# A graph layer with residual norm on one core: 98 node blocks by count matrix instead of 88, and 157 rounds of gathers about five steps apart instead of 173 rounds four apart

## The chip, the cores and the metric

One Trainium2 chip, one of its cores. The metric is the time of one execution in microseconds; the profile of one further execution is read beside it. Engines: TensorE (PE, its weight loads PEld), VectorE (DVE), ScalarE (ACT), GpSimd (POOL), SyncE (SP, which issues plain transfers).

## What is computed

12500 nodes with 128 features, 400000 edges sorted by destination, two edge types, two weight matrices for messages and one for the node itself.

```python
Xs = X[src]
msg = where(edge_types == 0, Xs @ W_data.T + b_data, Xs @ W_control.T + b_control)
agg = segment_sum(msg, dst, num_segments=12500)
out = relu(agg + (X @ W_self.T + b_self))
x = layernorm(X + out)
```

A message is linear in the source row, so the kernel sums source rows for each destination and type first, and multiplies by the weights after that.

## The kernel before, in words

Nodes are treated in two ways, at the same time.

**Dense nodes**, the first `BLOCKS * 64` (88 blocks, 5632 nodes). For a block of 64 nodes a count matrix is made that says how often each source row goes into each node and type. A block is eight *batches*. For a batch VectorE makes one-hot tables from the sorted keys (`make_onehots`, line 1136, tiles hot_p and hot_q), TensorE multiplies them (`build`, line 648), and ScalarE copies the product out as part of `cnt` (`evacuate`, line 860). One block later the whole block is *applied*: 98 matmuls of 128x385 (`apply`, line 664) multiply the counts with all node rows, held in three bf16 parts in SBUF. An apply is cut into eight pieces of 12 or 13 matmuls. VectorE then *posts* the block (`post`, lines 1210 and 1211): it adds the three parts out of the one PSUM bank `apply_ps` into `sd`. The first piece of the next apply waits for that post (`posted`), since it writes the same bank. TensorE turns the block (`turn_block`, lines 678 and 679), ScalarE takes it into `fin`.

**Gathered nodes**, the rest. Edge tiles from `GATHER_0` on are gathered row by row: GpSimd issues one indirect DMA for 128 edges (line 560). Ten make a *round*. TensorE adds them with small one-hot tables (`gather_sums`, line 630; lines 627 for the first twelve rounds, which are in f32), VectorE brings the parts together (`add_parts`), TensorE turns the result (`turn_sums`, lines 672 and 673), and VectorE adds it into the accumulator (`add_sums`, lines 1177 to 1183), at an address that it reads from a list. There are slots for two rounds: a round's gathers wait until the sums two rounds before are done, and further waits on `built` (the count of finished builds) spread them over the steps. Eight rounds make an epoch, at whose end VectorE moves the accumulator on (`next_epoch`, lines 1200 to 1203).

**Units.** As soon as 128 nodes, or a third of an epoch, are summed, a unit is put out: TensorE turns the input rows (line 692) and multiplies by the weights (`unit_out`, lines 714 to 717), VectorE and ScalarE do relu, residual and norm.

**The order** is fixed by one list of steps, written out for each engine by a loop over `STEPS`. In step s TensorE does, in this order: the sums of a round if s is in `gather_step`, the build of batch s, one job on the PSUM bank `misc` (turn of sums, of a block, of keys, search of starts at line 602, unit), and a piece of an apply. VectorE does, in this order: the post (in steps 16, 24, 32, ...), `add_parts`, `add_sums`, the starts, the unit, the round's one-hot table (`make_hot`, line 1041), the one-hots of batch s + 3, `next_epoch`, further preparation. A step holds one job on `misc` at most; `place` moves a job to the next free step. The block's apply begins at the steps 8, 16, 24, ..., and these are called block boundaries below.

**Start-up.** The keys of the dense edges are worked into a DRAM table in `DKCH` chunks (`prepare_dense_keys`, lines 1053 to 1057), one chunk a step from step 4 on. There is one buffer, `fin`, so that VectorE waits for the write of a chunk before it begins the next. ScalarE's first take of a block uses `fin` as well, and waits for all chunks.

Of the kernel before, what the change touches and what calls it, by code (L numbers as in the profile page):

```python
# [22 lines left out]
WIDE = 512  # L23

BLOCK = 64
BLOCKS = 88
DENSE = BLOCK * BLOCKS
GATHER_0 = 1395
EPOCH = 8
EPOCH_NODES = 4 * 2 * GT * EPOCH  # L30
MARGIN = 64
SPAN = EPOCH_NODES + 2 * MARGIN + WIN
WIN_0 = 4 * GATHER_0 - MARGIN
KEY_TILES = 1441
EW = 64
SLOTS = 20
F32_ROUNDS = 12
# [1 line left out]
AHEAD = 2  # L39
BUILD_AT = 0  # L40
APPLY_AT = BUILD_AT + 8
XB = 7
FIRST_X = 5
DKCH = 11
QUARTER = (0, 0, 0, 1, 1, 2, 2, 2, 3, 3)

Unit = namedtuple("Unit", "n0 r turn out dense buf c0")

# [1 line left out]
def gnn_resnorm(nc, x, src, dst, etype, w_data, b_data, w_ctrl, b_ctrl, w_self, b_self, out):  # L50
    N, _ = x.shape
    E, = src.shape
    TILES = E // P
    GROUPS = (TILES - GATHER_0) // GT
    PAIRS = GROUPS // 2
    EPOCHS = -(-PAIRS // EPOCH)
    BATCHES = BLOCKS * 8
    KGROUPS = -(-BLOCKS // 4)
    XBLOCKS = -(-N // P)
    XCH = XBLOCKS // XB  # L60
    XLAST = N - (XBLOCKS - 1) * P
    KCOLS = KEY_TILES // DKCH
    LISTS = [min(P, GROUPS - b * P) for b in range(-(-GROUPS // P))]
    assert (TILES - GATHER_0) % (2 * GT) == 0 and BLOCKS % 2 == 0 and XBLOCKS % XB == 0 and DENSE > WIN_0
    assert KEY_TILES % DKCH == 0 and SLOTS == AHEAD * 2 * GT

    places = (BATCHES + APPLY_AT) // 4 - (0 if BLOCKS == 86 else 1)
    spare = places - PAIRS
    left_out = {2 * ((places * (2 * i + 1) // (2 * spare)) // 2) + 1 for i in range(spare)}
    gather_step = [4 * j for j in range(places) if j not in left_out][:PAIRS]  # L70
    assert len(gather_step) == PAIRS
    taken = set()

    def place(s):
        while s in taken:
            s += 1
        taken.add(s)
        return s
# [3 lines left out]
    ptr_step = {g: place(8 if g == 1 else 32 * (g - 1)) for g in range(1, KGROUPS)}  # L82
    block_step = [place(APPLY_AT + 8 * k + 10) for k in range(BLOCKS)]
    assert all(b == a + 1 for a, b in zip(gather_step, sum_step))
# [61 lines left out]
    def dkeys_at(s):  # L146
        return s - 3 if 3 < s < DKCH + 3 else None

# [18 lines left out]
    with ctx:  # L167
# [8 lines left out]

        key_dram = nc.dram_tensor("key_dram", [KEY_TILES * P * 3 // (3 * EW), 3 * EW], F32).ap()

# [77 lines left out]
        def region(b0, nb, dt):  # L256
# [122 lines left out]

        E0 = GATHER_0 * P  # L380
        src_g, dst_g, typ_g = (a[E0:E].rearrange("(g e) -> g e", e=L) for a in (src, dst, etype))
        src_k, dst_k, typ_k = (a[0:KEY_TILES * P].rearrange("(c p e) -> c p e", c=DKCH, p=P)
                               for a in (src, dst, etype))
        src_v, dst_v, typ_v = (a.rearrange("(t e) -> t e", e=P) for a in (src, dst, etype))
        key_flat = key_dram.rearrange("r w -> (r w)").rearrange("(c p e) -> c p e", c=DKCH, p=P)
        key0_flat = key0_dram.rearrange("r w -> (r w)").rearrange("(p e) -> p e", p=P)
# [9 lines left out]
        def _(sp):  # L396
# [20 lines left out]
            def load_unit(i, n0, r):  # L417
                sp.dma_start(x_u[0:r, i % 3, :], x[n0:n0 + r, :]).then_inc(xu_loaded[i % 3], 16)
# [9 lines left out]
            def store_dkeys(c):  # L428
                sp.wait_ge(dkeys_ready, c + 1)
                if c == 0:  # L430
                    sp.dma_start(key0_flat, dk_f).then_inc(dkeys_written, 16)
                sp.dma_start(key_flat[c, :, :], dk_f).then_inc(dkeys_written, 16)
# [17 lines left out]
            for c in range(3, XCH):  # L450
# [4 lines left out]
                if c == 5:  # L455
                    sp.wait_ge(win_taken, 1)
                    load_window(1)
                    for i in range(3):
                        load_unit(i, units[i].n0, units[i].r)
            for c in range(1, DKCH):  # L460
                store_dkeys(c)
# [53 lines left out]
        @block.gpsimd  # L515
        def _(pool):
            pool.memset(ident[:, :], 0.0).then_inc(ident_zero, 1)
            pool.iota(part_i[:, 0:1], pattern=[[0, 1]], base=0, channel_multiplier=1).then_inc(iota_done, 1)
            pool.wait_ge(ident_zero, 1)
            pool.affine_select(out=ident[:, :], in_=ident[:, :], compare_op=ALU.not_equal, fill=1.0, base=0,  # L520
                               pattern=[[-1, P]], channel_multiplier=1).then_inc(ident_ready, 1)
            pool.iota(hot_i[:, :], pattern=[[TYPE_STEP, 2], [1, WIN]], base=0, channel_multiplier=0
                      ).then_inc(iota_done, 1)
            pool.iota(low_all, pattern=[[EPOCH_NODES, EPOCHS], [0, 2 * EPOCH]], base=WIN_0,
                      channel_multiplier=0).then_inc(iota_done, 1)
            pool.iota(iota_q[:, :], pattern=[[1, 2 * XBLOCKS]], base=0, channel_multiplier=0
                      ).then_inc(iota_done, 1)
            pool.iota(iota_i[:, :], pattern=[[2, 2], [4, 64], [1, 2]], base=0, channel_multiplier=0
                      ).then_inc(iota_done, 1)

            def gather_keys(g):

                pool.wait_ge(ptr_ready, g + 1)
                if g < 2:
                    pool.wait_ge(dkeys_written, 16 * (DKCH + 1 if g else 2))
                for h in range(2):
                    pool.indirect_dma_start(  # L537
                        out=key_raw[:, h, :], out_offset=None, in_=key_dram if g else key0_dram,
                        in_offset=bass.IndirectOffsetOnAxis(ap=key_at[:, h:h + 1], axis=1),
                    ).then_inc(keys_gathered, 16)  # L540

            pool.wait_ge(rows_ready, 1)
            for ps in range(PAIRS):
                if ps == 0:
                    pool.wait_ge(lists_stored, 2)
                if ps * 2 % P == 0 and ps > 0:
                    pool.wait_ge(lists_stored, 2 * (ps * 2 // P + 1))
                if ps >= AHEAD:
                    pool.wait_ge(rows_used, ps - AHEAD + 1)
                if ps == F32_ROUNDS:  # L550
                    pool.wait_ge(x3_stored, 16 * (XCH + 1))
                for i in range(2 * GT):
                    if ps >= AHEAD and i and QUARTER[i] != QUARTER[i - 1]:
                        n = gather_step[ps - AHEAD] + QUARTER[i]
                        if n < BATCHES:
                            pool.wait_ge(built, 2 * (n + 1))
                    slot = (2 * GT * ps + i) % SLOTS
                    col = (2 * ps + i % 2) * GT + i // 2
                    early = ps < F32_ROUNDS
                    pool.indirect_dma_start(  # L560
                        out=rows_f[:, slot, 0:D] if early else rows[:, slot, 0:ROW],
                        out_offset=None, in_=x if early else x3_dram,
                        in_offset=bass.IndirectOffsetOnAxis(ap=src_t[:, col:col + 1], axis=0),
                    ).then_inc(gathered[slot], 16)
                    if ps == 0 and i == 5:
                        gather_keys(0)
                if ps in key_round:
                    gather_keys(key_round[ps])

            pool.wait_ge(flag_ready, 1)  # L570
            general = pool.value_load(flag[0:1, 0:1], min_val=0, max_val=1)
            with pool.If(general > 0):
                pool.iota(iota_late, pattern=[[1, LW]], base=0, channel_multiplier=0).then_inc(iota_done, 1)
                with pool.Fori(0, TILES) as t:
                    pool.wait_ge(late_loaded, (t + 1) * 48)
                    pool.sem_inc(late_turn, 1)
                    pool.indirect_dma_start(
                        out=late_x, out_offset=None, in_=x,
                        in_offset=bass.IndirectOffsetOnAxis(ap=late_i[:, 0:1], axis=0),
                    ).then_inc(late_gathered, 16)  # L580
# [386 lines left out]
        def _(dve):  # L967
            steps = [0]

            def step(ins):  # L970

                ins.then_inc(dve_step, 1)
                steps[0] += 1
                dve.wait_ge(dve_step, steps[0])
# [115 lines left out]
            def take_starts(g):  # L1090
# [14 lines left out]
                step(last)  # L1105
                written = KEY_TILES * P if g else K * P
                dve.tensor_scalar(key_at[:, :], ptr[:, 3, :], float(written - EW), 3.0, ALU.min, ALU.mult
# [285 lines left out]
```

## Time and profile before

| | us |
|---|---|
| median of 3 runs | 2314.22 (2313.12 to 2315.35) |
| the profiled execution, its own time | 2312.84 |
| span in the profile, first to last instruction | 2311.1 |
| TensorE matmuls busy | 2226.4 |
| GpSimd busy | 1688.9 |
| VectorE busy | 1273.6 |
| ScalarE busy | 1227.2 |

Busy time of an engine is the union of its instructions, averaged over stages with different limits. The chain of waits goes back from the last instruction, at each step to what released it, and so says how long each instruction moved the end. Lines are those of the kernel before; in the changed kernel the code below line 64 stands three lines higher.

### The profile page before, as it was taken

The page shows a single profiled execution, that of the slowest core. Times are in us where ns is not written, and L with a number is a line of the kernel's source. Part 1 is how long each engine was busy: PE and PEld are TensorE (multiplying, and loading weights), DVE is VectorE, ACT ScalarE, POOL GpSimd, SP SyncE. Part 2 cuts the span into 40 slices and gives each one's busy share as a digit, 9 for nine tenths or more (in the row PEclk, how much of TensorE's full clock was granted, in tenths as well). Part 3 has the DMA queues.
Part 4 walks back from the last instruction along what each step waited for, and adds up shares of the span by engine and source line. Part 5 has one row for each costly group of instructions (what it writes and reads, how often), then busy time and mean ns, then how long its engine had stood idle before and what let it go on. Part 6 is the DMA issues. An engine that isn't in the chain of part 4 may idle for free.

```text
span 2311.1 us, 47819 instructions
## 1 busy us (share of the span) xinstructions
PE 2226.4 (96%) x17776; PEld 1288.7 (56%) x17776; DVE 1273.6 (55%) x4037; ACT 1227.2 (53%) x1997; POOL 1688.9 (73%) x1785
## 2 busy tenths in 40 slices
PE   3699999999999999999999999999999999999998
PEld 2356555555555555555555555555555555555555
DVE  8454555555555555556555554555555555555553
ACT  6445555555555555555555555555555555555553
POOL 6567776777777777777777777777777777777772
PEclk9899999999999999999999999999999999999999
DMA  8822332333333333323333332333333332333331
GB/s 218 259 59 74 85 87 77 87 86 89 87 86 86 85 87 88 87 84 88 85 87 88 84 90 83 85 85 87 87 85 89 85 88 84 87 87 84 88 88 36
DMA packets 150382, 211.44 MB, mean 91 GB/s; under 512 B 35299, under 2 KB 120726, under 8 KB 150148
## 3 DMA queue, kind: packets, MB, share of 16 engines
q0 software_dynamic: 83232, 170.57, 26.4%
q1 hardware_dynamic: 54177, 28.15, 4.4%
q10 hardware_dynamic: 12738, 9.60, 1.3%
q8 instruction: 146, 2.39, 0.4%
q14 instruction: 89, 0.72, 0.1%
HBM read 189.78 MB, written 18.41 MB: 90 GB/s over the span
## 4 chain that ended last, share of the span: by engine, by line
PE 86%; POOL 5%; DMA 3%; issue 3%; DVE 2%; SPq 1%; DVEq 0%; ACT 0%
PE apply_ps L664 57%; PE build L648 13%; PE sum_ps L630 6%; POOL rows L560 5%; PE misc L673 2%; PE misc L714 2%; DMA key_dram<-fin 2%; PE misc L692 1%; PE misc L717 1%; PE misc L715 1%; PE misc L716 1%; PE misc L679 1%; DMA rows<-x_dram,src_t 1%; PE misc L672 1%; PE misc L602 1%
## 5 line engine op out<-in xcount | busy, mean ns | idle before, releaser
L560 POOL DMA_INDIRECT rows<-x_dram,src_t x1610 | 1523.9, 947 | 497.9 <-issue 461.9
L860 ACT ACTIVATE cnt<-build 128x784 bf16<-128x784 f32 x1408 | 1082.5, 820 | 1006.7 <-PE build L648 977.3
L664 PE MATMUL apply_ps<-x,cnt 128*128 128x385 bf16 x8624 | 1545.8, 328 | 3.4 <-DVE sd L1211 3.4
L664 PEld LDWEIGHTS apply_ps<-x,cnt 128*128 128x128 bf16 x8624 | 849.3, 100 | 531.2 <-issue 40.7
L648 PE MATMUL build<-hot_q,hot_p 64*128 64x196 bf16 x5632 | 375.0, 251 | 25.2 <-ACT cnt L860 22.4
L1136 DVE TENSOR_TENSOR hot_q<-const_ps,key_pq 128x784 bf16<-128x784 bf16 x704 | 391.4, 556 | 0.0
L648 PEld LDWEIGHTS build<-hot_q,hot_p 64*128 64x128 bf16 x5632 | 206.0, 95 | 249.1 <-issue 227.1
L1181 DVE TENSOR_TENSOR acc_deg<-misc,acc_deg 2x32 f32 x346 | 62.0, 179 | 488.9 <-PE misc L673 378.1
L1136 DVE TENSOR_TENSOR hot_p<-const_ps,key_pq 128x512 bf16<-128x512 bf16 x704 | 291.9, 415 | 33.7 <-DVE acc L1183 20.6
L630 PE MATMUL sum_ps<-rows,hot 128*64 128x385 bf16 x1610 | 168.6, 332 | 9.0 <-DMA rows<-x_dram,src_t 8.7
L560 POOL DMA_INDIRECT rows<-in_x,src_t x120 | 120.6, 1005 | 63.6 <-issue 33.8
L1191 DVE TENSOR_TENSOR zg<-t_mask,sum_ps 128x2 f16<-128x2 f32 x161 | 25.2, 157 | 214.0 <-PE sum_ps L630 214.0
L1041 DVE TENSOR_TENSOR hot<-const_ps,key_t 128x640 bf16<-128x640 f32 (+1 forms) x173 | 141.1, 815 | 0.0
L630 PEld LDWEIGHTS sum_ps<-rows,hot 128*64 128x64 bf16 x1610 | 79.3, 109 | 91.5 <-issue 51.5
L1216 DVE SCALAR_TENSOR_TENSOR y_sb<-misc,x_u 128x128 f32<-128x128 f32 (+3 forms) x105 | 30.7, 292 | 155.6 <-PE misc L717 154.8
L1193 DVE TENSOR_REDUCE sg<-sum_ps 128x128 f32<-128x384 f32 x161 | 88.8, 552 | 0.0
L1183 DVE TENSOR_TENSOR acc<-misc,acc 128x64 f32 x346 | 78.0, 225 | 2.0 <-issue 2.0
L673 PE MATMUL misc<-ident,sg 128*128 128x128 f32 x173 | 57.3, 331 | 0.0
L537 POOL DMA_INDIRECT key_raw<-key_dram,key_at x44 | 41.9, 953 | 19.9 <-issue 13.1
L893 ACT ACTIVATE out_sb<-y_sb,shift,rstd 128x128 f32<-128x128 f32 (+3 forms) x105 | 51.2, 487 | 0.4 <-DVE shift L1229 0.4
L714 PE MATMUL misc<-w_t,x_t 128*128 128x128 f32 (+3 forms) x210 | 50.0, 320 | 0.1
L1211 DVE TENSOR_REDUCE sd<-apply_ps 128x128 f32<-128x384 f32 x88 | 48.5, 551 | 0.0
(182 smaller groups left out, 1008.8 us busy)
## 6 DMA issues: line engine op xcount, KB each, us to landing
rows<-x_dram,src_t POOLq DMA_INDIRECT x1610
x_dram<-x ACTq DMA_DIRECT2D x13, 672.0 KB
cnt<-in_x SPq DMA_DIRECT2D x13, 448.0 KB, 5.3
x_u<-in_x SPq DMA_DIRECT2D x43, 64.0 KB
out<-out_sb SPq DMA_DIRECT2D x43, 64.0 KB
key_dram<-fin SPq DMA_DIRECT2D x12, 196.5 KB, 4.0
x_u<-in_x SPq DMA_DIRECT2D x40, 53.5 KB
out<-out_sb SPq DMA_DIRECT2D x40, 53.5 KB
```

Source lines behind the costliest of these rows:

```text
L560: pool.indirect_dma_start(out=rows_f[:, slot, 0:D] if early else rows[:, slot, 0:ROW], out_offset=None, in_=x if early else x3_dram, in_of ...
L630: last = pe.matmul(sum_ps[part, 0:ROW + 1], hot_b[:, ps % 3, st, :], rows[:, slot, 0:ROW + 1], start=(j == 0), stop=(j == GT - 1))
L648: last = pe.matmul(build_ps[z][:, o:o + 2 * XBLOCKS], hot_p[half, slot, :, i], hot_q[half, slot, :, i], start=True, stop=True)
L664: last = pe.matmul(apply_ps[:, 0:385], cnt[:, k % 2, b, :], x3[:, b, 0:385], start=(b == 0), stop=(b == XBLOCKS - 1))
L673: pe.transpose(misc[:, 0:P], sg[:, ps % 2, 0:D], ident[:, :]).then_inc(misc_full, 1)
L714: pe.matmul(o, x_t[:, i % 2, 0:v.r], w_t[:, 0, :], start=True, stop=False)
L860: act.activation(o, i.rearrange("p h (m b) -> p b h m", b=XBLOCKS), ACT.Copy).then_inc(evacuated, 1)
L1041: dve.tensor_tensor(to[:, ps % 3, :, :], const_ps[:, HOT].unsqueeze(1).to_broadcast([P, 2 * GT, 2 * WIN]), keys.unsqueeze(2).to_broadcast( ...
L1136: last = dve.tensor_tensor(to[:, z:z + 2, :, :], table.unsqueeze(1).to_broadcast([P, 2, w, 2]), keys.unsqueeze(2).to_broadcast([P, 2, w, 2 ...
L1181: dve.tensor_tensor(dw, misc[0:2, P + 32 * g:P + 32 * g + 32], dw, ALU.add)
L1183: dve.tensor_tensor(aw, misc[:, 64 * g:64 * g + 64].rearrange("p (t w) -> p t w", t=2), aw, ALU.add).then_inc(acc_step, 1)
L1193: dve.tensor_reduce(sg[:, ps % 2, 0:D], sum_ps[:, 0:ROW].rearrange("p (k d) -> p d k", k=3), AX.X, ALU.add).then_inc(sg_ready, 1)
```

## The change

Ten blocks more are dense, 16 rounds fewer are gathered; the table of rounds is spread evenly in place of every fourth step with a few left out; the gathers of a round are released two at a time over five steps in place of three, two, three, two over four. The table of dense keys covers 1605 tiles in 15 chunks of 107 columns.

```diff
-BLOCKS = 88
+BLOCKS = 98
-GATHER_0 = 1395
+GATHER_0 = 1555
-KEY_TILES = 1441
+KEY_TILES = 1605
-DKCH = 11
-QUARTER = (0, 0, 0, 1, 1, 2, 2, 2, 3, 3)
+DKCH = 15
+FIFTH = (0, 0, 1, 1, 2, 2, 3, 3, 4, 4)
...
-    places = (BATCHES + APPLY_AT) // 4 - (0 if BLOCKS == 86 else 1)
-    spare = places - PAIRS
-    left_out = {2 * ((places * (2 * i + 1) // (2 * spare)) // 2) + 1 for i in range(spare)}
-    gather_step = [4 * j for j in range(places) if j not in left_out][:PAIRS]
+    gather_step = [(BATCHES + 4) * j // PAIRS for j in range(PAIRS)]
...
-                    if ps >= AHEAD and i and QUARTER[i] != QUARTER[i - 1]:
-                        n = gather_step[ps - AHEAD] + QUARTER[i]
+                    if ps >= AHEAD and i and FIFTH[i] != FIFTH[i - 1]:
+                        n = gather_step[ps - AHEAD] + FIFTH[i]
                         if n < BATCHES:
                             pool.wait_ge(built, 2 * (n + 1))
```

Batches go from 704 to 784, rounds from 173 to 157, epochs from 22 to 20, key groups from 22 to 25, dense units (with the one of the tail) from 44 to 49, gathered units from 65 to 59.

TensorE at a block boundary, before: the last piece of one block's apply (13 matmuls), the sums of a round, the build of the boundary's step, and the first piece of the next apply.

```order
L664 MATMUL apply_ps<-x,cnt 128x385 x13
L630 MATMUL sum_ps<-rows,hot 64x385 x10
L648 MATMUL build<-hot_q,hot_p 128x196 x8
L664 MATMUL apply_ps<-x,cnt 128x385 x12
L648 MATMUL build<-hot_q,hot_p 128x196 x8
L672 MATMUL misc<-picks,zg 2x64
L673 MATMUL misc<-ident,sg 128x128
```

The same engine in the changed kernel, at the boundary of step 72:

```order
L627 MATMUL sum_ps<-rows,hot 64x385 x10
L645 MATMUL build<-hot_q,hot_p 128x196 x8
L661 MATMUL apply_ps<-x,cnt 128x385 x12
L645 MATMUL build<-hot_q,hot_p 128x196 x8
L669 MATMUL misc<-picks,zg 2x64
L670 MATMUL misc<-ident,sg 128x128
L661 MATMUL apply_ps<-x,cnt 128x385 x13
L645 MATMUL build<-hot_q,hot_p 128x196 x8
L661 MATMUL apply_ps<-x,cnt 128x385 x12
```

The round has moved from the boundary's own step to two steps ahead of it, and one build alone stands between the last piece and the first.

VectorE at a boundary, before: one-hots, the post (zd, sd), and the parts of the round whose sums stand in the same step, then one-hots again.

```order
L1136 TENSOR_TENSOR hot_p<-const_ps,key_pq 128x512
L1136 TENSOR_TENSOR hot_q<-const_ps,key_pq 128x784
L1210 TENSOR_TENSOR zd<-t_mask,apply_ps 128x2
L1211 TENSOR_REDUCE sd<-apply_ps 128x128
L1191 TENSOR_TENSOR zg<-t_mask,sum_ps 128x2
L1193 TENSOR_REDUCE sg<-sum_ps 128x128
L1136 TENSOR_TENSOR hot_p<-const_ps,key_pq 128x512
L1136 TENSOR_TENSOR hot_q<-const_ps,key_pq 128x784
```

The same engine in the changed kernel at step 72, from the second half of the round's additions on:

```order
L1174 TENSOR_LOAD off_i
L1174 ISA x2
L1178 ISA
L1178 TENSOR_TENSOR acc_deg<-misc,acc_deg 2x32
L1180 ISA
L1180 TENSOR_TENSOR acc<-misc,acc 128x2x32
L1133 TENSOR_TENSOR hot_p<-const_ps,key_pq 128x512
L1133 TENSOR_TENSOR hot_q<-const_ps,key_pq 128x784
L1207 TENSOR_TENSOR zd<-t_mask,apply_ps 128x2
L1208 TENSOR_REDUCE sd<-apply_ps 128x128
L1038 TENSOR_TENSOR hot<-const_ps,key_t 128x640
```

The additions of the round and a pair of one-hots now stand in the step just ahead of the post.

VectorE in the start-up of the changed kernel, steps 15 and 16: a chunk of keys, the first post, and the additions that follow it.

```order
L1050 CAST fin<-acc 128x107
L1051 TENSOR_SCALAR acc<-acc 128x107
L1052 CAST fin<-acc 128x107
L1053 TENSOR_SCALAR acc<-acc 128x107
L1054 SCALAR_TENSOR_TENSOR fin<-acc 128x107
L1207 TENSOR_TENSOR zd<-t_mask,apply_ps 128x2
L1208 TENSOR_REDUCE sd<-apply_ps 128x128
```

Before, the last chunk stood in step 13; now four more stand in the steps 14 to 17, two of them ahead of the first post and two behind it.

## Rows read from the trace of the kernel before

**Rows 1.** The page, busy us (share of the span) and instructions of each engine.

```profile
PE 2226.4 (96%) x17776; PEld 1288.7 (56%) x17776; DVE 1273.6 (55%) x4037; ACT 1227.2 (53%) x1997; POOL 1688.9 (73%) x1785
```

**Rows 2.** Windows: stretch, its us, each engine's busy us, PEclk, DMA share, GB/s.

```profile
200.00:2250.00 2050.00, 2040.55 (x16361) 1177.43 (x16359) 1129.69 (x3589) 1105.48 (x1798) 1545.10 (x1634) 1.00 0.31 86
```

**Rows 3.** Chain of waits, steady steps: start us, us by which it moved the end.

```profile
1001.38 0.12 PE misc L672
1001.50 0.26 PE misc L673
1001.75 1.98 PE apply_ps L664 x12
1003.74 0.46 PE build L648 x8
...
1007.01 2.25 PE apply_ps L664 x13
1009.27 0.94 PE sum_ps L630 x10
...
1010.66 2.08 PE apply_ps L664 x12
...
1018.71 0.42 PE misc L714 x2
1019.13 0.22 PE misc L715 x2
...
1019.80 2.14 PE apply_ps L664 x13
...
1074.86 0.64 PE misc L602 x4
```

**Rows 4.** The page, gathers on GpSimd: busy us, mean ns, idle before by releaser.

```profile
L560 POOL DMA_INDIRECT rows<-x_dram,src_t x1610 | 1523.9, 947 | 497.9 <-issue 461.9
```

**Rows 5.** Waits: engine, line, waited for; us in total, times, longest us.

```profile
PE sum_ps L630 <- DMA rows<-x_dram,src_t: 8.7, 13, 1.1
```

**Rows 6.** Timeline of the start-up: first and last chunk, TensorE after two waits.

```profile
65.79 0.25 DVE L1053 CAST fin<-acc 128x131 f32<-128x131 int32 x1
...
100.72 0.26 DVE L1053 CAST fin<-acc 128x131 f32<-128x131 int32 x1 [4.08 <-DMA key_dram<-fin]
...
117.85 0.52 PE L648 MATMUL build<-hot_q,hot_p 64*128 64x196 bf16 x8 [1.45 <-DVE hot_q L1136]
...
118.50 0.33 DVE L1057 SCALAR_TENSOR_TENSOR fin<-acc 128x131 f32<-128x131 int32 x1
...
121.81 4.02 PE L664 MATMUL apply_ps<-x,cnt 128*128 128x385 bf16 x12 [3.44 <-DVE sd L1211]
```

**Rows 7.** Post at a boundary: timeline (start, us), TensorE by chain; the tail.

```profile
1021.98 0.16 DVE L1210 TENSOR_TENSOR zd<-t_mask,apply_ps 128x2 f16<-128x2 f32 x1 [0.23 <-PE apply_ps L664]
1022.06 0.55 DVE L1211 TENSOR_REDUCE sd<-apply_ps 128x128 f32<-128x384 f32 x1
...
1023.34 0.24 PE misc L692
...
2298.09 0.19 PE L678 MATMUL misc<-picks,zd 128*2 128x64 f16 x1 [0.81 <-DVE sd L1211]
```

**Rows 8.** Timeline of VectorE after the turn of a round's sums.

```profile
1004.30 0.56 DVE L1136 TENSOR_TENSOR hot_q<-const_ps,key_pq 128x784 bf16<-128x784 bf16 x1
...
1005.84 0.56 DVE L1136 TENSOR_TENSOR hot_q<-const_ps,key_pq 128x784 bf16<-128x784 bf16 x1
```

**Rows 9.** Timeline of VectorE, first and last instruction of an epoch's move.

```profile
884.58 0.32 DVE L1200 COPY acc<-acc 128x320 f32<-128x320 f32 x1
...
885.73 0.33 DVE L1203 MEMSET acc_deg<- 2x320 f32 x1
```

**Rows 10.** Windows over two moments of the start-up, columns as in rows 2.

```profile
117.90:118.40 0.50, 0.47 (x8) 0.23 (x8) 0.47 (x4) 0.10 (x1) 0.00 (x0) 1.00 0.00 0
121.90:125.70 3.80, 3.80 (x12) 1.52 (x11) 0.57 (x2) 0.00 (x0) 2.86 (x4) 0.50 0.18 52
```

## The prediction

> **What bounds the kernel now.** I read the page's busy times first, then the steady stretch by windows, then the chain of waits step by step, then who waits for whom, and last the two places where the order of work changes.
>
> The busy times put TensorE first [rows 1]. A busy share proves little by itself, so the window over the steady stretch comes next: TensorE is busy 2040.55 of 2050.00 us at a granted clock of 1.00 [rows 2]. Only 9.45 us are idle there. The chain shows that this time is real work: 12 matmuls of the apply advance it by 1.98 us, which is 165 ns each, and 385 columns at the upper level of 2.4 GHz take 160 ns [rows 3]. So nothing is stretched; each matmul added costs its full time, each one removed gives it back. GpSimd is the other crowded engine (1523.9 us of gathers, [rows 4]), but it holds TensorE up for little: the sums wait 8.7 us in all for gathered rows [rows 5]. That is nearly the whole idle time of the steady stretch.
>
> **The change, priced part by part.** Steps mean the loop that the engines share: one batch of count matrix and an eighth of an apply each.
>
> *Ten more blocks.* A block is 8 steps. Its 98 apply matmuls are six groups of 12 at 1.98 us and two of 13 at 2.15 us (2.14 or 2.15 in the chain), 16.2 us; its eight builds are 8 x 0.46 = 3.7 us; its turn is a small matmul and a transpose of the forms that take 0.12 and 0.26 us for a round, 0.38 us [rows 3]. Two blocks make one dense unit: transpose 0.26, as that of a turn, then four products, 0.42 + 3 x 0.22, so 1.34 us, half of it 0.67 us. Four blocks share one 0.64 us search of starts and two transposes of keys (an estimate of 0.4 us from the 0.26 us transpose), 0.25 us a block. Sum: 16.2 + 3.7 + 0.38 + 0.67 + 0.25 = 21.2 us. Ten blocks: **+212 us**.
>
> *Sixteen fewer rounds.* A round's ten sums take 0.94 us; the apply ahead of them is 2.25 instead of 2.15 us and the one after 2.08 instead of 1.98 us; its turn is 0.38 us [rows 3]. That is 1.52 us. Eight rounds end an epoch with three units of about 1.3 us, 0.49 us a round. Together 2.0 us. As a test: from step 16 (121.81, [rows 6]) to the end of the last apply (2298.09 - 0.81 of wait, [rows 7]) lie 2175 us, some 86 blocks and 169 rounds; 86 x 21.2 + 169 x 2.0 + 9 us of waits make 2170. One of the removed rounds lies in the first twenty steps, where TensorE waits anyway; the other fifteen give **-30 us**.
>
> *Gathers spread out.* With 10 x 1.25 us (0.947 us each and 497.9 / 1610 = 0.31 idle before it, [rows 4]) in a round of about 13 us (2175 / 169) the gather queue is nearly full now; at five steps, about 14 us, it has slack. The 8.7 us of [rows 5] go: **-9 us**. The added waits stand on GpSimd, behind them only later gathers and the key gathers. The last pair is released four steps after a slot's round and is used about ten steps after it, some six steps or 15 us later, so I cost them at nothing. The cover is that distance.
>
> *The order at a block's end.* This is the hidden part. The first apply of a block waits for VectorE's post of the block before it (line 1210, 1211). In the kernel before, all 87 such boundaries coincide with a round: the ten sums and the build, 0.94 + 0.46 us, run while VectorE posts. In [rows 7] the post starts at 1021.98 and is through by 1022.61, while the build ends only at 1023.34. Now the rounds move past the boundaries. Counting the steps from the table, the last round lies 0, 1, 2, 3 and 4 steps before the boundary at 18, 21, 19, 18 and 21 of 97 boundaries. What a bare post costs stands at the tail: the next TensorE instruction, at 2298.09, begins 0.81 us after the apply's end and waits for sd all that time [rows 7]. A build covers 0.46 of it.
> - Distance 0: covered as now. Distance 1: build plus the round's turn, 0.84 us, cover it.
> - Distance 2: VectorE adds the round's sums in the step just before. From the end of the turn (1001.76) to the end of the next one-hot (1004.30 + 0.56) it needs 3.1 us [rows 8]; the post then ends at 3.7 and TensorE resumes at 3.85. TensorE's own way is 2.15 + 0.46 = 2.61. It waits 1.2 us, less what another job in that step covers (0.64 for a search of starts in six cases, 0.26 for a transpose in three, a whole unit in three), more where keys are prepared (three). About 17 us over 19 boundaries.
> - Distance 3: two one-hots and the next round's hot stand before the post. They end 4.64 us after the turn [rows 8], TensorE's apply ends at 4.6, so the bare 0.38 us. But six of the 18 also have an epoch's move there, 1.48 us from 884.58 to 886.06 [rows 9], six a key preparation and six a unit, each about another 0.6 to 1 us, with some cover. About 17 us.
> - Distance 4: 0.34 us in the eight cases with no other job, 3 us.
>
> A matmul restarted after a wait costs about 0.1 us more, as after a round [rows 3], some 45 times: 4 us. Together **+41 us**, bounds 0 (the posts stay hidden) and 110 us (all 58 boundaries at distance 2 to 4 pay 1.9 us, the dearest case).
>
> *Keys in 15 chunks instead of 11.* In the first steps VectorE handles one chunk a step, and before each it waits for the write of the last, as in the 4.08 us of [rows 6]. Ten chunks last from 65.79 to 118.83, 5.3 us each, and TensorE waits behind them (3.44 us for the post at 121.81). Fourteen smaller ones, 107 columns instead of 131, at about 5.0 us end near 137 us; the first take of a block on ScalarE also needs the last write. Step 20 starts about **+8 us** later, bounds 0 and +16 (all four at 5.3 us less the 3.1 us that a step takes anyway would be +9, a late write and a slow clock add the rest). The changed column counts and the shorter third list touch nothing on the path.
>
> The sum on the profiled execution, 2312.84 us: 212 - 30 - 9 + 41 + 8 = +222, so 2534.8 us. The median of the runs is 1.4 us above that execution. **Forecast: 2536 us.** A measurement here cannot tell less than 0.2%, 4.6 us, from no change.
>
> The clock: after a wait of 1.45 us the granted clock stays at 1.00, after one of 3.44 us the next apply runs at 0.50, the level of 1.2 GHz, 4.02 us for what takes 2.14 [rows 6, 10]. The Trainium skill, TensorE: Matmul & The Clock Gate, Why this matters for your kernels, asks that bursts of matmuls not be parted by long idle gaps, since the clock then falls back. The trace agrees in both rows; by the rule alone the dearest of the new waits could each bring a slow apply, which is the third rival.
>
> **The rivals.**
> 1. *The posts stay hidden.* If VectorE reaches the post earlier than I lay out, or TensorE's queue absorbs the waits, the 41 us vanish: 2495 us. For it: VectorE is busy just 55% of the time. Against: the tail's 0.8 us is longer than a build whatever VectorE does.
> 2. *GpSimd sets the pace, so fewer rounds win.* Place: the gather queue, L560. Sixteen rounds fewer are 16 x 12.5 = 200 us less on it, six more key gathers 7.5 us more; were TensorE only waiting on it, the time would be about 2120 us, faster. It decides once TensorE's matmuls have slack of 180 us in the steady stretch. For it: the queue is used for 12.5 of 13 us. Against: 9.45 us idle [rows 2] and 165 ns a matmul. The Trainium skill, Perfetto Trace Analysis, Identifying the Most-Contended Engine, calls matmul busy time a bad measure and asks for the share of weight loads; that is 56% here [rows 1], under GpSimd's 73%, which would make GpSimd the bound. By that rule about 2120 us; the steady row decides against it.
> 3. *The clock falls after the new waits.* Twelve to forty waits of over 1 us, each with an apply at half clock, add 2 us apiece (4.02 against 2.14 us, [rows 3, 6]): 2560 to 2615 us.
> 4. *The change does not pace as it says:* a late pair of gathers makes a round's sums wait. One us in each of 145 rounds gives 2680; it needs a landing later than 15 us after issue, and the present sums wait almost never with less room.
>
> **How the numbers follow.** Forecast 0.63, rival 1 0.17, rival 3 0.14, rival 4 0.03, rival 2 0.02, between it and no change 0.01. The forecast's own range is 2512 to 2560; with the hidden posts and the milder half of the clock case the range is 2490 to 2575. All but rivals 2 and the last sliver are slower: 0.97; same 0.01, faster 0.02.
>
> **What would show it.** TensorE's busy time should rise by about 180 us. The waits list should name the apply (L661 there) waiting for sd, some 35 to 60 times, 30 to 50 us, where now it does so once for 3.4 us. The sums' wait for rows should be near zero, GpSimd's wait for builds large. Fourteen chunk rows should end near 137 us. If the wait for sd is under 10 us, my order at the block's end is wrong; if a 12-matmul apply advances by another time than 1.98 us in the steady stretch, the price of a block is.

## The result, and the profile after

The changed kernel takes 2552.9 us (median of 8 runs, 2550.63 to 2554.9) against 2314.4 us of the kernel before, a ratio of 1.103 (95% interval 1.1018 to 1.1042). It is slower, as forecast; the forecast of 2536 us was 17 us too low and the range held the time. The profiled execution took 2550.1 us, 237.3 us more than that of before, where the sum of the terms was 222.

The page of the changed kernel: busy time of each engine, then two groups of instructions, the gathers and the apply.

```profile
PE 2419.0 (95%) x19233; PEld 1390.3 (55%) x19233; DVE 1317.2 (52%) x4162; ACT 1353.5 (53%) x2177; POOL 1537.5 (60%) x1631
...
L557 POOL DMA_INDIRECT rows<-x_dram,src_t x1450 | 1370.6, 945 | 835.9 <-PE build L645 438.4
...
L661 PE MATMUL apply_ps<-x,cnt 128*128 128x385 bf16 x9604 | 1721.1, 328 | 28.0 <-DVE sd L1208 25.1
```

TensorE is busy 192.6 us longer than in [rows 1], where about 180 was named as a sign. GpSimd is busy 151 us less, and its idle time before a gather is 836 us where [rows 4] had 498: it now waits for TensorE's builds. The kernel got slower while its second busiest engine got freer.

Windows over the steady stretch, the first as in [rows 2], the second longer for comparisons among kernels of 98 blocks:

```profile
200.00:2250.00 2050.00, 2012.82 (x16079) 1155.10 (x16078) 1058.97 (x3347) 1107.76 (x1783) 1283.02 (x1358) 1.00 0.26 72
...
200.00:2450.00 2250.00, 2206.31 (x17620) 1265.56 (x17620) 1161.46 (x3668) 1214.03 (x1953) 1407.44 (x1489) 1.00 0.26 72
```

TensorE is idle for 37.2 of the 2050 us, where it was 9.45 in [rows 2]; the granted clock stays at 1.00. The list of waits says what the idle time is (us in total, times, longest us):

```profile
POOL rows L557 <- PE build L645: 480.6, 552, 8.4
...
DVE fin L1050 <- DMA key_dram<-fin: 26.4, 11, 5.0
PE apply_ps L661 <- DVE sd L1208: 25.1, 29, 5.5
PE misc L681 <- DVE key_n L1120: 24.8, 18, 2.2
```

The sums' wait for gathered rows [rows 5] has no row any more. The wait for the post (sd) is there, but smaller than its sign: 29 times and 25.1 us, 5.5 of them in the start-up, where 35 to 60 times and 30 to 50 us were named. As large, and not named in advance as a wait of its own, is that of the key turn (line 681) for the keys that VectorE prepares (key_n).

The timeline at three places: step 72, where a round stands two steps ahead of the boundary; a key turn one step past a boundary; and the start-up.

```profile
127.28 3.48 PE L661 MATMUL apply_ps<-x,cnt 128*128 128x385 bf16 x12 [5.51 <-DVE sd L1208]
...
133.09 0.30 DVE L1054 SCALAR_TENSOR_TENSOR fin<-acc 128x107 f32<-128x107 int32 x1
...
140.02 0.53 PE L645 MATMUL build<-hot_q,hot_p 64*128 64x196 bf16 x8
...
301.69 0.56 DVE L1133 TENSOR_TENSOR hot_q<-const_ps,key_pq 128x784 bf16<-128x784 bf16 x1
302.16 0.15 DVE L1207 TENSOR_TENSOR zd<-t_mask,apply_ps 128x2 f16<-128x2 f32 x1
302.22 0.55 DVE L1208 TENSOR_REDUCE sd<-apply_ps 128x128 f32<-128x384 f32 x1
...
302.92 1.81 PE L661 MATMUL apply_ps<-x,cnt 128*128 128x385 bf16 x10 [1.16 <-DVE sd L1208]
...
1048.15 0.23 DVE L1180 TENSOR_TENSOR acc<-misc,acc 128x64 f32 x1
...
1048.88 0.56 DVE L1133 TENSOR_TENSOR hot_q<-const_ps,key_pq 128x784 bf16<-128x784 bf16 x1
...
1049.97 0.32 DVE L1120 SCALAR_TENSOR_TENSOR key_n<-key_raw,key_ok 128x128 f32<-128x128 f32 x1
...
1050.43 0.30 PE L681 MATMUL misc<-ident,key_n 128*128 128x128 f32 x1 [1.52 <-DVE key_n L1120]
```

At step 72 the post follows at once on VectorE's one-hots and TensorE waits 1.16 us; 1.2 was predicted. At 1050.43 a round stands one step ahead of the boundary: its turn takes the boundary's one job, so the key turn moves a step on, and VectorE reaches its keys only after the round's additions (to 1048.38) and the one-hots. In the start-up, the apply of step 16 starts 5.5 us later than in [rows 6], and the build of step 20, at 140.02, 4.3 us later than in the kernel before:

```profile
135.74 0.52 PE L648 MATMUL build<-hot_q,hot_p 64*128 64x196 bf16 x8
```

### The profile page after: what moved, and what is told of

Same layout as the page of the kernel before. It is cut to its first block, busy times and chain, and to the rows that moved or that the text cites. A ratio compares the mean times of both kernels' runs of the same rounds, so it can differ in the third digit from the quotient of the medians.

```text
span 2548.3 us, 50828 instructions
## 1 busy us (share of the span) xinstructions
PE 2419.0 (95%) x19233; PEld 1390.3 (55%) x19233; DVE 1317.2 (52%) x4162; ACT 1353.5 (53%) x2177; POOL 1537.5 (60%) x1631
## 4 chain that ended last, share of the span: by engine, by line
PE 88%; DVE 6%; issue 2%; DMA 2%; DVEq 1%; SPq 1%; ACT 0%; ACTq 0%
PE apply_ps L661 59%; PE build L645 13%; PE sum_ps L627 5%; PE misc L711 2%; PE misc L670 2%; DMA key_dram<-fin 2%; DVEq L1174 1%; PE misc L676 1%; PE misc L689 1%; DVE hot_q L1133 1%; PE misc L714 1%; PE misc L712 1%; PE misc L713 1%; PE misc L669 1%; DVE acc L1180 1%
## 5 line engine op out<-in xcount | busy, mean ns | idle before, releaser
L557 POOL DMA_INDIRECT rows<-x_dram,src_t x1450 | 1370.6, 945 | 835.9 <-PE build L645 438.4
L857 ACT ACTIVATE cnt<-build 128x784 bf16<-128x784 f32 x1568 | 1205.5, 820 | 1104.9 <-PE build L645 1103.1
L661 PE MATMUL apply_ps<-x,cnt 128*128 128x385 bf16 x9604 | 1721.1, 328 | 28.0 <-DVE sd L1208 25.1
L661 PEld LDWEIGHTS apply_ps<-x,cnt 128*128 128x128 bf16 x9604 | 933.0, 100 | 634.1 <-issue 67.2
L645 PE MATMUL build<-hot_q,hot_p 64*128 64x196 bf16 x6272 | 416.3, 250 | 30.5 <-ACT cnt L857 20.3
L1133 DVE TENSOR_TENSOR hot_q<-const_ps,key_pq 128x784 bf16<-128x784 bf16 x784 | 436.1, 556 | 0.0
L1133 DVE TENSOR_TENSOR hot_p<-const_ps,key_pq 128x512 bf16<-128x512 bf16 x784 | 325.6, 415 | 35.7 <-DVE acc L1180 20.3
L1213 DVE SCALAR_TENSOR_TENSOR y_sb<-misc,x_u 128x128 f32<-128x128 f32 (+2 forms) x104 | 30.3, 291 | 166.6 <-PE misc L714 165.8
L890 ACT ACTIVATE out_sb<-y_sb,shift,rstd 128x128 f32<-128x128 f32 (+2 forms) x104 | 51.0, 490 | 0.8 <-DVE shift L1226 0.8
L711 PE MATMUL misc<-w_t,x_t 128*128 128x128 f32 (+2 forms) x208 | 49.6, 320 | 0.0
```

What stands on the lines that cost most here:

```text
L557: pool.indirect_dma_start(out=rows_f[:, slot, 0:D] if early else rows[:, slot, 0:ROW], out_offset=None, in_=x if early else x3_dram, in_of ...
L645: last = pe.matmul(build_ps[z][:, o:o + 2 * XBLOCKS], hot_p[half, slot, :, i], hot_q[half, slot, :, i], start=True, stop=True)
L661: last = pe.matmul(apply_ps[:, 0:385], cnt[:, k % 2, b, :], x3[:, b, 0:385], start=(b == 0), stop=(b == XBLOCKS - 1))
L711: pe.matmul(o, x_t[:, i % 2, 0:v.r], w_t[:, 0, :], start=True, stop=False)
L857: act.activation(o, i.rearrange("p h (m b) -> p b h m", b=XBLOCKS), ACT.Copy).then_inc(evacuated, 1)
L1133: last = dve.tensor_tensor(to[:, z:z + 2, :, :], table.unsqueeze(1).to_broadcast([P, 2, w, 2]), keys.unsqueeze(2).to_broadcast([P, 2, w, 2 ...
```

## The experiments

Two theories on the order at a block's end ran against each other. Mine: the wait is there because VectorE is late (additions and one-hots ahead of the post), and because no sums stand on TensorE to cover the post. The rival: only the cover on TensorE counts, or the waits are not the cause at all and blocks cost more than reckoned. In the kernels below lines shift by a few; names stay.

**The 98 blocks with a round on every boundary.** Only the table changes; all 157 rounds stay.

```diff
-    gather_step = [(BATCHES + 4) * j // PAIRS for j in range(PAIRS)]
+    gather_step = sorted([8 * k for k in range(BLOCKS)] +
+                         [8 * (BLOCKS * (2 * i + 1) // (2 * (PAIRS - BLOCKS))) + 4 for i in range(PAIRS - BLOCKS)])
```

> The changed kernel with the same 98 blocks and 157 rounds, but a round on every block boundary (98 of them) and 59 in the middle of blocks. Theory (the post of a block is uncovered where no round stands on the boundary): the 44 us that TensorE waits for sd and for the keys from step 18 on go, so about 2509 us; fewer than 8 us of waits for sd and key_n are left. Rival (the waits come from VectorE being loaded by 98 blocks, whatever the place of the rounds): no change, 2553 us. Rival (rounds four steps apart fill the gather queue again): sums wait for rows by 10 us or more, so about 2520 us or above.

Measured: 2500.36 us, ratio to before 1.0808 (1.079 to 1.0826), 52.5 us under the changed kernel. The window:

```profile
200.00:2450.00 2250.00, 2249.49 (x18036) 1294.76 (x18034) 1196.88 (x3758) 1241.92 (x2000) 1441.70 (x1523) 1.00 0.28 74
```

TensorE is idle for 0.5 us in 2250, where the changed kernel has 43.7. So the even spacing costs about 50 us, and the ten blocks for sixteen rounds, with four more chunks of keys, the remaining 186 us over the kernel before. The 2500 us are 9 us under the 2509 that were expected: some 8 us of work that the wait list does not show go with the waits, as is shown further below.

**The 88 blocks with the even table.** The other half of the change by itself: blocks and rounds as before, the table line of the change.

> The kernel before with its 88 blocks and 173 rounds, only the table of rounds spread evenly, 4.09 steps apart. The last round lies 0, 1, 2, 3, 4 steps before the boundary at 19, 23, 21, 21, 3 of 87 boundaries. Theory: by the changed kernel's waits (0.87 us at distance 2, 0.82 at 3, 0.19 at 4) some 36 us, with the keys one step late up to 45 us, so 2350 to 2359 us. Rival (the spread alone costs nothing, all of the change is blocks): 2314 us.

Measured: 2352.0 us, ratio 1.0162 (1.0145 to 1.0179). Its waits:

```profile
PE misc L681 <- DVE key_n L1120: 20.7, 16, 1.9
...
PE apply_ps L661 <- DVE sd L1208: 17.7, 21, 3.1
```

The same two waits come with the table alone, at the old number of blocks. They belong to the spacing. Of the 39.6 us between the two profiled executions 27.4 are idle time of TensorE behind step 20, 5.2 are longer work, 2.5 lie at the start and 4.5 at the tail.

**The old pacing of the gathers in the changed kernel.** `QUARTER` back in place of `FIFTH`.

> The changed kernel with the gathers of a round released three, two, three, two over four steps as before, in place of two at each of five. Theory (the gather queue has slack at five steps a round, its pacing hides nothing and costs nothing): 2553 us, within 3. Rival (the pacing over five steps holds gathers up or relieves the transfers): a difference of more than 5 us.

Measured: 2553.29 us, ratio 1.1032 (1.1013 to 1.105), no difference. Two gathers behind each of five steps cost nothing and hide nothing, as costed.

**A second buffer for the key chunks, 98 blocks.** A tile `fin_1` takes every other chunk, with a semaphore of its own, so that VectorE waits for the write before last. ScalarE's first take then waits for the writes out of `fin` alone.

```diff
+        fin_1 = sb("fin_1", [P, 3 * KCOLS])
-        dkeys_written = sem("dkeys_written")
+        dkeys_written = [sem(f"dkeys_written{i}") for i in range(2)]
...
-                    sp.dma_start(key_flat[c, :, :], dk_f).then_inc(dkeys_written, 16)
+                    sp.dma_start(key_flat[c, :, :], dk_f[c % 2]).then_inc(dkeys_written[c % 2], 16)
...
-                if c:
-                    dve.wait_ge(dkeys_written, 16 * (c + 1))
+                if c >= 2:
+                    dve.wait_ge(dkeys_written[c % 2], 16 * (c // 2 + 1 - c % 2))
```

> The changed kernel with a second buffer for the chunks of dense keys, so that VectorE waits for the write of the chunk before the last one. Theory (the start-up is bound by VectorE's wait for each write): step 20 comes 15 to 28 us earlier, 2525 to 2538 us, and the wait of VectorE for key_dram falls from 26 us to under 8. Rival (loads of the next chunk or ScalarE's evacuation bind the start-up just behind it): under 6 us gained, with a new wait on acc or on build in its place.

Measured: 2544.49 us, ratio 1.0995 (1.0977 to 1.1013): 8.4 us won, less than expected. Step 20 starts at 133.40 instead of 140.02, and the list of waits shows what came next:

```profile
DVE fin L1054 <- DMA acc<-in_edge_type: 17.8, 7, 4.1
```

The loads of the next chunk bind just behind the writes; the rival was right on this, though the gain is above its 6 us.

**The same buffer in the kernel before.**

> The kernel before with a second buffer for the key chunks, so that VectorE no longer waits for the write of a chunk. In the changed kernel this edit gave 8.5 us. My theory: the start-up is on the path here too, with eleven chunks in place of fifteen; step 20 starts 4 to 7 us earlier and nothing takes that back: 2306 to 2310 us, faster than both kernels. Rival: the gather queue is used for 12.5 of about 13 us a round, so a start that is earlier on TensorE only makes the sums wait for rows; that wait grows from 8.7 us to 13 us or more and the time stays within 3 us of 2314.

Measured: 2307.62 us against 2315.01, ratio 0.9967 (0.9955 to 0.9979): 0.3% faster than the kernel before, a small gain but clear of its interval. Step 20 starts at 131.41 us (before 135.74), and the sums wait no longer than in [rows 5]:

```profile
PE sum_ps L634 <- DMA rows<-x_dram,src_t: 8.2, 13, 1.1
```

The profiled executions lie 3.7 us apart, so nearly all of the 4.3 us gained at step 20 is kept to the end, and the gather queue still keeps up. The medians lie 7.4 us apart; single executions of one kernel differ by some 4 us here, and where the rest comes from is not shown.

**A round one step ahead of every boundary, then two steps.** The table of the aligned kernel, moved by one step, with the first round left at step 0; for two steps, 2 stands in place of both the 1 and, at the end, the 3.

```diff
-    gather_step = [(BATCHES + 4) * j // PAIRS for j in range(PAIRS)]
+    gather_step = sorted([0] + [8 * k - 1 for k in range(1, BLOCKS)] +
+                         [8 * (BLOCKS * (2 * i + 1) // (2 * (PAIRS - BLOCKS))) + 3 for i in range(PAIRS - BLOCKS)])
```

> The 98-block kernel with a round one step ahead of every block boundary (the other rounds four steps from those). My theory: the build and the turn of the round's sums (0.46 + 0.38 us) cover the post of 0.81 us, so TensorE does not wait and the time is that of the table with a round on every boundary, 2500 us, within 5 us; TensorE idle under 12 us from 200 to 2450 us. Rival: only sums directly between the last piece of an apply and the first of the next cover the post; then every boundary waits 0.35 us or more and restarts, and the time is 2530 to 2545 us.

Measured: 2558.63 us, ratio 1.1051 (1.1034 to 1.1068), outside both expectations. The waits of TensorE:

```profile
PE misc L682 <- DVE key_n L1121: 41.6, 25, 2.8
...
PE apply_ps L662 <- DVE sd L1209: 7.8, 2, 7.0
```

On the post my theory holds: of 97 boundaries one waits for sd by 0.8 us, the other 7.0 us are in the start-up. But all 24 later key turns are pushed past their boundary and wait 1.6 us each. The profiled execution lies 61.6 us over that of the aligned kernel: 36 us are idle time, 17 longer work, 3.7 lie at the start and 5 at the tail. Of the work, 12 us are in the turns of sums, which advance by 0.37 instead of 0.29 us on average: at a boundary part of the post still shows there. That one step ahead is free was right for the post and wrong for the keys.

> The 98-block kernel with a round two steps ahead of every block boundary. My theory: VectorE is late here, since it has the additions of the round and a pair of one-hots before the post; the changed kernel lost 16.5 us at 18 such boundaries, 0.9 us each, so 97 of them cost about 85 us and their restarts 5: 2575 to 2600 us, the wait for sd and for key_n together 75 to 95 us. Rival: only the cover on TensorE counts, 0.35 us a boundary less what jobs cover: 2525 to 2545 us.

Measured: 2610.27 us, ratio 1.1285 (1.1267 to 1.1302).

```profile
PE apply_ps L662 <- DVE sd L1209: 50.7, 51, 10.6
PE misc L682 <- DVE key_n L1121: 41.0, 25, 2.6
```

Both waits together, 92 us, lie in the range of my theory and well over the rival's; the time is 10 us above it. Against the aligned kernel the idle time is 86 us longer, start and tail 8 us, and the work 15 us, where I had set 5 for restarts. Restarts are not what it is: the 57 applies of 12 behind a wait of their own advance by 2.07 us, no more than the others.

**The post ahead of the one-hots, a round two steps ahead.** VectorE posts in the step before, ahead of its one-hots.

```diff
-                if posted_at(s) is not None:
-                    post(posted_at(s))
...
+                if posted_at(s + 1) is not None:
+                    post(posted_at(s + 1))
                 if batch_at(s + 3) is not None:
                     make_onehots(batch_at(s + 3))
```

> The same table, a round two steps ahead of every boundary, but VectorE posts before the last pair of one-hots instead of behind it. My theory: the part of the wait that comes from VectorE's lateness, about 0.8 us of the bare 1.2, goes; 0.35 us of plain latency stays where no job stands between: 2525 to 2550 us, 40 to 60 us under the kernel without this edit. Rival (lateness does not count): no change against that kernel; or the one-hots, now behind the post, come late for their build and the time is the same or higher.

Measured: 2595.37 us, ratio 1.1212 (1.1194 to 1.1229), 15 us won where 40 to 60 were expected. Its waits:

```profile
PE misc L682 <- DVE key_n L1121: 55.9, 25, 2.6
...
PE apply_ps L662 <- DVE sd L1209: 16.9, 24, 7.6
```

The wait for the post falls by 34 us, so VectorE's lateness was the cause of most of it. The gain was given back in two ways. The keys, behind post and one-hots, come 15 us later in all. And the clock falls behind these longer waits, here at one of them, in the timeline and in windows ahead of the wait and behind it:

```profile
1467.90 0.45 PE L682 MATMUL misc<-ident,key_n 128*128 128x128 f32 x1 [2.43 <-DVE key_n L1121]
...
1468.35 3.45 PE L662 MATMUL apply_ps<-x,cnt 128*128 128x385 bf16 x12
```

```profile
1464.00:1465.40 1.40, 1.40 (x15) 0.68 (x12) 0.37 (x3) 0.00 (x1) 0.95 (x1) 1.00 0.28 70
1467.90:1471.90 4.00, 4.00 (x18) 2.11 (x20) 2.19 (x5) 0.38 (x1) 0.04 (x1) 0.61 0.10 26
```

The granted clock is 1.00 before the wait and 0.61 over the 4 us behind it, part of them at the lower level of 1.2 GHz; the apply takes 3.45 us. From 200 us on, this happened behind 15 of the key turns. The 24 applies behind key turns advance by 2.92 us on average, against 2.19 without this edit, which makes 18 us.

**Keys a step earlier, in the changed kernel.** The last test goes back to the changed kernel and takes away its two waits, one after the other.

```diff
-                if keys_at(s + 1) is not None:
-                    prepare_keys(keys_at(s + 1))
+                if keys_at(s + 2) is not None:
+                    prepare_keys(keys_at(s + 2))
```

> The changed kernel with the keys of a block group prepared by VectorE one step earlier. My theory: the 18 waits of TensorE for key_n (24.8 us in all, 22.5 after the start-up) come from that preparation standing behind a round's additions and a pair of one-hots; a step earlier it is off the path. Some 3 us of it come back as waits for the post, since the key turn no longer stands so long between: 2528 to 2538 us against 2553. Rival: VectorE is as late a step earlier, and the preparation only delays what stands behind it: 2549 us or more.

Measured: 2539.44 us, ratio 1.0968 (1.0949 to 1.0986), 13.5 us won. The waits of TensorE:

```profile
PE apply_ps L661 <- DVE sd L1208: 35.6, 38, 5.6
...
PE misc L681 <- DVE key_n L1120: 2.6, 1, 2.6
```

All waits for keys behind the start-up are gone. Ten us of them, not three, came back as waits for the post.

**Keys a step earlier, and the post ahead of the one-hots.** Both edits in the changed kernel.

> The same, and VectorE also posts before the last pair of one-hots ahead of a boundary instead of behind it. My theory: both edits together leave only plain latency of the post, about 0.35 us where no job stands between; the waits for sd fall from 25 to under 13 us and those for key_n stay near zero: 2513 to 2527 us, so that some 30 of the 41 us that I put on the order at a block's end are given back without moving a round. Rival: the one-hots, now behind the post, come late for the builds, and what is won at the boundary is lost there: above 2530 us.

Measured: 2513.35 us, ratio 1.0859 (1.0841 to 1.0877), 39.5 us under the changed kernel with no round moved.

```profile
PE apply_ps L661 <- DVE sd L1208: 8.5, 17, 2.5
PE misc L599 <- DVEq L1183: 7.3, 1, 7.3
PE misc L681 <- DVEq L1183: 4.1, 6, 1.0
```

The post keeps 8.5 us. Six key turns keep 4.1 us: they stand right behind the turn of a round, and wait until VectorE has added that round and left the bank `misc` (line 1183). The 7.3 us of line 599 lie in the start-up, as in the changed kernel. The early post pays here, since the keys no longer stand behind it. The order of VectorE's work is the cause of most of the loss at the block's end; the aligned table is 13 us lower still.

## Why the prediction was right, and where it was short

Each term stands against what the traces show from the start of the build of step 20 to the end of the last apply, less TensorE's idle time there. That work is 2151.9 us before, 2340.2 in the aligned kernel and 2348.4 after; the idle time is 9.6, 3.4 and 45.6 us.

| term | predicted, us | measured, us |
|---|---|---|
| ten blocks more, fifteen rounds fewer | +212 - 30 = +182 | +188.3 (aligned less before) |
| idle: gathers' waits gone, posts at the block's end | -9 + 37 = +28 | +36.0 |
| matmuls restarted after a wait | +4 | +8.2 (work, after less aligned), not in restarted matmuls |
| start-up, keys in 15 chunks | +8 | +4.3 |
| tail | 0 | +0.4 |
| sum | +222 | +237.2 |

**Blocks and rounds.** The mechanism held: TensorE is the bound and every matmul counts. The size failed in one step, "six groups of 12 at 1.98 us and two of 13 at 2.15 us", with 2.25 and 2.08 us put down to a round beside them. The chain of the changed kernel, start and us by which it moved the end:

```profile
1001.26 1.98 PE apply_ps L661 x12
...
1006.52 2.25 PE apply_ps L661 x13
...
1032.08 2.15 PE apply_ps L661 x13
...
1034.69 2.08 PE apply_ps L661 x12
...
1037.23 2.08 PE apply_ps L661 x12
```

The first and the third stand behind a job on `misc`, the other three directly behind a build, with no round beside them. So the 0.1 us belongs to every step without a job. From step 20 on such steps are 268 after and 187 before, 81 more, so 8 us; the fifteen rounds were credited 3 us too much. That is 11 us more, 193 in all. The 5 us between this and the 188.3 are about what the sums' waits had cost in the kernel before beyond their own time: after 200 us its 161 rounds of sums advance by 166.5 us, at 0.94 us each they would by 151.5, and only 8.7 of the 15 are listed as waits. In the aligned kernel, whose sums wait for no rows there, a round's sums take 0.95 us from start to start.

**The order at a block's end.** Summed over the timeline, boundaries at distance 2 wait 16.5 us (17 predicted), at distance 3 14.7 (17), at distance 4 3.9 (3), key turns at the boundary included. That this is so near is in part luck. The first applies themselves wait 22 of these 35 us and the key turns 13; the prediction priced the posts alone and let the preparation of keys only delay them. In the kernel with the keys a step earlier the posts come to 30 us behind the start-up (35.6 less 5.6) where 37 were priced, and TensorE's idle time is 12.7 us shorter: that much the keys add. The step that failed is "Distance 1: build plus the round's turn, 0.84 us, cover it". They cover the post, all but some 0.1 us (next paragraph), but they push the key turn past the boundary, and six such turns wait 9.0 us, as at 1050.43 above. This is about the whole gap between 28 and 36. The aligned kernel and the last two experiments show that these waits are the loss, and VectorE's order the cause of most of them.

**Restarts.** The 4 us were to come from matmuls that start again after a wait, "about 0.1 us more, as after a round". Neither half holds: the 0.1 us came from steps without a job, and in the changed kernel the 30 applies of 12 behind a wait of their own advance by 2.07 us, the other 549 by 2.08. The 8.2 us lie in what stands ahead of a wait, from start to start less the listed idle time: a build takes 0.53 us there instead of 0.46, a search of starts 0.72 instead of 0.55, the turn of sums at 20 boundaries with the round one step ahead 0.42 instead of 0.29. They are a part of the same waits that the list does not show.

**Gathers and keys.** The waits for rows went, as predicted. The last chunk ends at 133.4 us, not 137: a chunk's write now holds VectorE up for 2.4 us (26.4 in 11 waits), and the start costs 4.3 us of the 8.

**The rivals.** The posts did not stay hidden (25.1 us). GpSimd did not set the pace: sixteen rounds fewer left it idle. The Trainium skill, Perfetto Trace Analysis, Identifying the Most-Contended Engine, asks for two measures of TensorE, the share of peak work (MFU) and the share of weight loads; the prediction took the second alone. By the second, 55% against GpSimd's 60%, GpSimd would be named once more; the time went up with TensorE's matmuls, so the measurement decides against that one here. The first is about 75% in both kernels, an estimate from the apply, the builds and the sums on the two pages of the profile, at the peak that the Trainium skill states in Perfetto Trace Analysis, Roofline; that is above GpSimd's 73% and 60%, so the rule taken whole does not name GpSimd. No gathers came late. Rival 3 compared 4.02 us for 12 matmuls with 2.14 us for 13 in [rows 3]; 12 of them last 2.14 us in the timeline below, so its price of 2 us stands. In the profiled execution of the changed kernel the clock did not fall in the steady stretch: the longest waits leave it at 1.00, as behind this one in the timeline of the changed kernel, with the window over the apply behind it.

```profile
1939.93 0.30 PE L681 MATMUL misc<-ident,key_n 128*128 128x128 f32 x1 [1.99 <-DVE key_n L1120]
...
1940.46 2.14 PE L661 MATMUL apply_ps<-x,cnt 128*128 128x385 bf16 x12
```

```profile
1940.20:1942.20 2.00, 1.88 (x13) 1.09 (x12) 1.72 (x5) 0.38 (x1) 0.20 (x1) 1.00 0.22 66
```

That rival was close, though. The kernel that waited up to 2.5 us paid it, and so did, by one slow apply of about 3.5 us each, the profiled executions with the old pacing and with the second buffer, whose waits are nearly those of the changed kernel.

## What to carry to other kernels

Where one engine is busy for 99% of the steady stretch, price a change by that engine's work alone, from advances in both kinds of neighbourhood; then ask of every wait that the old order hid what will stand in its cover's place. When work is moved in an order shared by several engines, follow everything that shares the moved step's slot: here a turn that took the one job of a step pushed another turn, whose data came late. Here the waits between two engines were cured on the waited-for engine, by putting the awaited work ahead of work that has slack, and one such cure alone fed the next wait.

## What the runs showed of the hardware

The granted clock after a wait was not decided by the wait's length alone. In the steady stretch of five kernels (the changed one, the even table at 88 blocks, and the tables one and two steps ahead, the last in both orders) none of some 120 applies behind a wait of 0.5 to 1.6 us was slow, the wait of a job just ahead of the apply included. Between 1.7 and 2.0 us 7 of 25 were slow, and the one of 1.99 us above was not. Over 2.0 us 15 of 23 were. The slow ones took 244 to 311 ns a matmul instead of 173, at a mean granted clock of 0.55 to 0.69; over every other apply behind a wait of 1.7 us or more it was 1.00. All 22 stood behind a key turn. The Trainium skill, TensorE: Matmul & The Clock Gate, Why this matters for your kernels, asks for bursts without long idle gaps, and the gaps it means are longer than any of these; the runs agree that gaps bring the clock down, and show that one of some 2 us is enough at times.

The chain gives an apply 1.98 us behind a job and 2.08 us behind a build, while the timeline has the next build start 2.08 us after the apply's start in both cases (1940.46 to 1942.54 us behind a key turn). So a job moves the end by some 0.1 us less than its own rows in the chain say: a round's turn, 0.12 + 0.26 us there, takes 0.29 us from start to start.
